# Graph layer with counted and gathered edges: 13 counted chunks to a step instead of 12, 22 gathered instead of 24

**Profiler page.** The page is one execution under the profiler, slowest core; times in us unless marked ns, Lnnn a source line. Parts: engine busy times, 40 slices in busy tenths (PEclk is TensorE's granted clock), DMA queues, the critical chain, the costliest instruction groups (busy, mean ns, idle before and its releaser), DMA issues.

```text
span 1547.7 us, 27755 instructions
## 1 busy us (share of the span) xinstructions
PE 1396.0 (90%) x8258; PEld 810.4 (52%) x8258; DVE 915.5 (59%) x1957; ACT 859.9 (56%) x1726; POOL 1140.3 (74%) x1181
## 2 busy tenths in 40 slices
PE   6667599999999999999999999999999999999996
PEld 5545155555555555555555555555555555555553
DVE  8987755655555555565656555555556565655552
ACT  4458556555555555556555555555655655555640
POOL 5772477777777777777777777777777777777775
PEclk9878799999999999999999999999999999999998
DMA  8117633333333333333333333333333333333332
GB/s 213 47 58 198 172 89 88 94 94 94 94 93 87 97 89 91 88 92 92 88 93 93 91 91 93 88 94 90 91 86 94 92 87 91 93 93 92 93 86 73
DMA packets 119510, 149.42 MB, mean 97 GB/s; under 512 B 21964, under 2 KB 101516, under 8 KB 119166
## 3 DMA queue, kind: packets, MB, share of 16 engines
q0 software_dynamic: 50256, 104.06, 26.6%
q1 hardware_dynamic: 69104, 43.57, 10.4%
HBM read 124.99 MB, written 22.56 MB: 95 GB/s over the span
## 4 chain that ended last, share of the span: by engine, by line
PE 50%; POOL 17%; DVE 12%; issue 10%; DMA 7%; ACT 3%; ACTq 0%; POOLq 0%; DVEq 0%; SPq 0%
PE bank L1428 26%; POOL XE L682 16%; PE bank L1419 12%; PE bank L1408 7%; DMA XE<-table,srci 6%; PE bank L1439 4%; DVE XE L1183 2%; DVE HB L932 2%; DVE XE L1178 1%; DVE XE L1177 1%; DVE XE L1163 1%; ACT XE L843 1%; DVE XE L1179 1%; DVE HB L921 1%; DVE XE L977 1%
## 5 line engine op out<-in xcount | busy, mean ns | idle before, releaser
L682 POOL DMA_INDIRECT XE<-table,srci x1047 | 1047.8, 1001 | 359.4 <-issue 292.5
L843 ACT CAST XE<-bank 128x462 f32 (+1 forms) x1548 | 769.1, 579 | 572.3 <-PE bank L1419 571.6
L1428 PE MATMUL bank<-HB,XE 128*128 128x387 bf16 x4214 | 862.4, 327 | 1.0 <-ACT XE L843 1.0
L1428 PEld LDWEIGHTS bank<-HB,XE 128*128 128x128 bf16 x4214 | 409.6, 97 | 286.0 <-ACT XE L843 1.3
L1163 DVE TENSOR_SCALAR XE<-XE,rel 128x1372 bf16<-128x1372 f16 x516 | 304.6, 597 | 268.0 <-PE bank L1419 265.7
L1419 PE MATMUL bank<-XE 128*128 128x462 bf16 (+1 forms) x1548 | 397.3, 358 | 23.7 <-DVE XE L1163 20.3
L1408 PE MATMUL bank<-XE 128*128 128x387 bf16 x1047 | 342.6, 327 | 62.5 <-DMA XE<-table,srci 24.5
L1419 PEld LDWEIGHTS bank<-XE 128*128 128x128 bf16 x1548 | 144.2, 97 | 170.0 <-DVE XE L1163 36.9
L1177 DVE COPY XE<-bank 128x129 f32<-128x129 f32 x131 | 37.9, 289 | 291.1 <-PE bank L1408 280.7
L1408 PEld LDWEIGHTS bank<-XE 128*128 128x128 bf16 x1047 | 101.3, 97 | 183.1 <-issue 68.2
L1148 DVE TENSOR_TENSOR XE<-bank,rel 128x1536 bf16<-128x1536 f32 x88 | 152.7, 1735 | 0.0
(11 more groups left out here) (155 smaller groups left out, 460.1 us busy)
## 6 DMA issues: line engine op xcount, KB each, us to landing
XE<-table,srci POOLq DMA_INDIRECT x1047, 2.7
XE<-in_x SPq DMA_DIRECT2D x97, 64.0 KB
XE<-own_rows SPq DMA_DIRECT2D x97, 64.0 KB
out_nodes<-XE SPq DMA_DIRECT2D x97, 64.0 KB, 1.9
table<-HB SPq DMA_DIRECT2D x4, 1358.0 KB, 12.1
XE<-in_x SPq DMA_DIRECT2D x6, 896.0 KB, 10.8
own_rows<-XE SPq DMA_DIRECT2D x5, 896.0 KB, 3.8
table<-HB SPq DMA_DIRECT2D x6, 388.0 KB, 8.4
```

The source lines that it names most:

```text
L682: pool.indirect_dma_start(G[:, n % SLOTS, :], None, table3[:, :], bass.IndirectOffsetOnAxis(ap=srci[:, c0 + j:c0 + j + 1], axis=0)).then_i ...
L843: A_.copy(A[s % 2][:, h0:h1, bass.ds(column, W14)], BUILD[i][:, 0:(h1 - h0) * W14].rearrange("p (h w) -> p h w", w=W14)).then_inc(counts_m ...
L1428: last = T.matmul(DENSE[s % 2][:, 0:3 * (D + 1)], A[s % 2][:, h, :], H3[:, h, 0:3 * (D + 1)], start=(h == 0), stop=(h == HI - 1), skip_gro ...
```

**Timings so far.**

| | before |
|---|---|
| median of three runs | 1552.96 us (1548.91 to 1556.37) |
| the profiled execution: its time, its span | 1549.64 us, 1547.7 us |
| TensorE matmul (PE) busy | 1396.0 us, 90% |
| GpSimd (POOL) busy | 1140.3 us, 74% |
| VectorE (DVE), ScalarE (ACT) busy | 915.5 us, 859.9 us |
| gathers (L682) | 1047 |
| dense matmuls (L1428), build matmuls (L1419) | 4214, 1548 |

**Task.**

```python
h = relu(layernorm(x))
norm = max(degree(dst), 1) ** -0.5
msg = concat([h[dst], h[src]], -1) @ W.T + b          # one message per edge
msg = (norm[src] * norm[dst])[:, None] * msg
out = x + segment_sum(msg, dst, 12500)
```

**Patch.** Groups have 11 gathered chunks, the block has 13 counted chunks, and the first group keeps 12. That makes 44 steps of 35 chunks and a last group of 11 (before: 43 steps of 36 and a last group of 3): 991 gathers, 572 builds of three matmuls each, 44 dense passes. A block of 13 chunks can reach past 128 node columns, so a row of A is 136 columns wide and the dense matmul reads its first 128. A takes more room, and the buffers behind it move up. One range check more is made.

```diff
-    GR = 12
-    GP = 12
+    GR = 11
+    FIRST = 12
+    GP = 13
@@
-    LAST_OFF = P - W14
+    PITCH = P + 8
+    LAST_OFF = PITCH - W14
@@ def builds_of(r):
-        return [(s + 1, q) for q in ((0, 1, 2, 3, 4, 5, 6), (7, 8, 9, 10, 11))[i]]
+        return [(s + 1, q) for q in ((0, 1, 2, 3, 4, 5, 6), (7, 8, 9, 10, 11, 12))[i]]
@@ def build_slots(r):
-        return {12: range(12), 7: (0, 1, 3, 5, 7, 8, 10), 5: (0, 2, 3, 5, 7), 0: ()}[len(BUILDS[r])]
+        return {13: (0, 0, 1, 2, 3, 4, 5, 6, 7, 8, 9, 10, 11), 7: (0, 1, 3, 5, 6, 8, 10), 6: (0, 2, 4, 5, 7, 9), 0: ()}[len(BUILDS[r])]
@@ def dense_part(r, j):
-        return HI * m // n, HI * (m + 1) // n
+        return (HI * m // n, HI * (m + 1) // n) if j < GR else (0, 0)
@@
-        AW = HI * P // 2
+        AW = HI * PITCH // 2
-        A = [EX[:, i * AW:(i + 1) * AW].bitcast(bf16).rearrange("p (h c) -> p h c", c=P) for i in range(2)]
+        A = [XE[:, i * AW:(i + 1) * AW].bitcast(bf16).rearrange("p (h c) -> p h c", c=PITCH) for i in range(2)]
@@ def clear_edge(i):
-                    V.memset(A[i][:, :, CLEAR:P], 0.0).then_inc(a_clear, 1)
+                    V.memset(A[i][:, :, CLEAR:PITCH], 0.0).then_inc(a_clear, 1)
@@ def dense(s, h0, h1):
-                        last = T.matmul(DENSE[s % 2][:, 0:3 * (D + 1)], A[s % 2][:, h, :], H3[:, h, 0:3 * (D + 1)],
+                        last = T.matmul(DENSE[s % 2][:, 0:3 * (D + 1)], A[s % 2][:, h, 0:P], H3[:, h, 0:3 * (D + 1)],
```

More of the change, by code:

```diff
@@ L90, in gnn_layer @@
     K = NR * GR + GP
-    CS = N1 * GR
+    CS = N1 * FIRST
     S = (REAL_CH - CS) // K
@@ L94, in gnn_layer @@
     TAIL = [(c, min(GR, REAL_CH - c)) for c in range(CT, REAL_CH, GR)]
-    RG = [(GR * r, GR) for r in range(N1)]
+    RG = [(FIRST * r, FIRST) for r in range(N1)]
     RG += [(CS + K * s + GR * i, GR) for s in range(S) for i in range(NR)]
@@ L233, in gnn_layer @@
         passed = rel[:, 0:S * (GP + 1)].rearrange("p (s k) -> p s k", k=GP + 1)
-        AW = HI * P // 2
+        AW = HI * PITCH // 2
         A0_STORED = sum(1 for i in range(PASSES) if CUTS[i] * D < AW)
-        A = [EX[:, i * AW:(i + 1) * AW].bitcast(bf16).rearrange("p (h c) -> p h c", c=P) for i in range(2)]
-        carve = [0]
+        A = [XE[:, i * AW:(i + 1) * AW].bitcast(bf16).rearrange("p (h c) -> p h c", c=PITCH) for i in range(2)]
+        carve = [2 * AW - XW]
         def in_x(words):
@@ L248, in gnn_layer @@
         G = in_x(SLOTS * H3ROW // 2).bitcast(bf16).rearrange("p (j r) -> p j r", r=H3ROW)
-        OH = [in_x(GR * P // 2).bitcast(bf16).rearrange("p (j n) -> p j n", n=P) for _ in range(2)]
+        OH = [in_x(FIRST * P // 2).bitcast(bf16).rearrange("p (j n) -> p j n", n=P) for _ in range(2)]
         OHL = [in_x(GP * P // 2).bitcast(bf16).rearrange("p (j n) -> p j n", n=P) for _ in range(2)]
@@ L279, in gnn_layer @@
         a_first_i = sb("a_first_i", [P, 2], i32)
-        limits = sb("limits", [P, 4], f32)
-        outside = sb("outside", [P, 9], f32)
+        limits = sb("limits", [P, 5], f32)
+        outside = sb("outside", [P, 10], f32)
         flag = sb("flag", [1, 2], f32)
@@ L623, in _ @@
             pool.wait_ge(base_ready, 1)
-            U.tensor_tensor(rel2[:, 0:CS].rearrange("p (r k) -> p r k", k=GR), dstT[:, 0:CS].rearrange("p (r k) -> p r k", k=GR),
-                            base[:, 0:CS:GR].unsqueeze(2).broadcast_to([P, N1, GR]), ALU.subtract)
+            U.tensor_tensor(rel2[:, 0:CS].rearrange("p (r k) -> p r k", k=FIRST), dstT[:, 0:CS].rearrange("p (r k) -> p r k", k=FIRST),
+                            base[:, 0:CS:FIRST].unsqueeze(2).broadcast_to([P, N1, FIRST]), ALU.subtract)
             for i in range(NR):
@@ L660, in _ @@
             link(U.tensor_tensor(passed, passed, gaps, ALU.mult))
-            U.tensor_scalar(RB[:, 0:N1], base[:, 0:CS:GR], place[:, 0:1], None, ALU.add)
+            U.tensor_scalar(RB[:, 0:N1], base[:, 0:CS:FIRST], place[:, 0:1], None, ALU.add)
             RBs = RB[:, N1:N1 + S * (NR + 1)].rearrange("p (s i) -> p s i", i=NR + 1)
@@ L793, in check_places @@
                 act.wait_ge(act_step, 7)
-                A_.activation(w1, offs[:, :, GP - 1:GP], ACT.Relu, scale=-1.0, bias=limits[:, 3:4],
-                              accum_out=outside[:, 7:8]).then_inc(outside_ready, 1)
+                column(A_.activation(w1, offs[:, :, GP - 1:GP], ACT.Relu, scale=-1.0, bias=limits[:, 3:4],
+                                     accum_out=outside[:, 7:8]))
+                act.wait_ge(act_step, 8)
+                A_.activation(w1, offs[:, :, GP:GP + 1], ACT.Relu, bias=limits[:, 4:5],
+                              accum_out=outside[:, 8:9]).then_inc(outside_ready, 1)
             for u in range(NU + 1):
@@ L847, in _ @@
                     slots = build_slots(r)
-                    for j in range(GR):
+                    for j in range(FIRST):
                         for n in range(len(BUILDS[r])):
@@ L907, in _ @@
             V.memset(limits[:, 3:4], float(FIRST_OFF))
+            V.memset(limits[:, 4:5], -float(P))
             dve.wait_ge(consts, 5)
@@ L1029, in _ @@
                     dve.wait_ge(outside_ready, 1)
-                    link(V.tensor_reduce(outside[:, 8:9], outside[:, 0:8], AX.X, ALU.add))
+                    link(V.tensor_reduce(outside[:, 9:10], outside[:, 0:9], AX.X, ALU.add))
                     V.memset(rel2[P // 2:P, REAL_CH - 1:REAL_CH], FAR)
@@ L1337, in _ @@
                     pe.wait_ge(deg_ready, PAIRS)
-                    T.transpose(DEG[0:1, 0:P], outside[:, 8:9], ident[:, :]).then_inc(outside_turned, 1)
+                    T.transpose(DEG[0:1, 0:P], outside[:, 9:10], ident[:, :]).then_inc(outside_turned, 1)
             quick = flag_value(pe)
```

**Outcome.** Slower: a run takes 0.83% more time than it did.

The changed kernel takes 1565.67 us (median of four runs, 1565.48 to 1566.21) against 1553.12 us for the kernel before, run beside it: a ratio of 1.0083, with a 95% interval of 1.0058 to 1.0107. It is slower by some 12.5 us. The profiled execution has a span of 1563.4 us, where before had 1547.7 us: 15.7 us more.

The account below looks back on a forecast made before the run. TensorE was taken to bound the steps, GpSimd's gathers adding little; 1354 us before against 1371 after made 17 us more on 1553, less a little for pauses from late gathers not named so: 1566 us, between 1545 and 1582.

Parts of the forecast that it names:

- Gathers hold a step back by only some 0.4 us.: In the steps of the kernel before: waits of TensorE for late gathers add on average only some 0.4 us a step.
- TensorE's own step grows by about 0.25 us, the pauses where a turn ends staying as they are.: In each step: two gathered matmuls (0.17 us each) out, a build (0.58) in, 31.0 to 31.2 us, pauses unchanged.
- The terms of the sum: Whole kernel: 1354 us before; after, steps 1342, last step with tail about 27, one more build 2: 1371 us.
- The other side: Turn-end pauses are mostly the gathers' pace: step falls to 30.3 us, 44 steps end near 1530 us; faster had 0.13.

**Why the prediction was right, and where it was off.**

The prediction was 1566 us, slower; measured were 1565.67 us. Its main point held: TensorE, not GpSimd, sets the length of a step, and the change gives TensorE one step more. That the number fits to 0.3 us is luck, as the terms below show.

**The main cause.** A step costs TensorE a dense pass of 98 matmuls, some 16 us of its 31, however many chunks the step holds. The change takes two gathered chunks (a fetch and one matmul) out of a step, at 0.165 us of TensorE each, and puts in one counted chunk (a build of three matmuls), at 0.58 us: 35 chunks instead of 36 for a step that is no cheaper on TensorE, so 44 steps instead of 43. With groups of 11 gathered chunks alone, steps of 34, the kernel took 1566.0 us against 1545.5 us for the kernel before beside it; with the block of 13 alone, steps of 37, it took 1539.2 us. Per chunk a step costs 0.869 us before, 0.885 us after, 0.885 us with 11 alone and 0.860 us with 13 alone. The pitch of 136 columns alone moved the median by 2.3 us, and its profiled execution had steps of 31.20 us, against 31.28 before.

**"Gathers hold a step back by only some 0.4 us."** Right: with the fetches of the steps and the tail left out, the kernel before ran steps of 30.81 us instead of 31.28, so 0.47 us. The forecast had it from 31.4 less 31.0, both a little too long. GpSimd's rows alone, without a pause between gathers, look like those of the bound, and by them the change would have given 2.6 us a step; but the timeline of TensorE showed a whole step without a late fetch that was hardly shorter. Without fetches the changed kernel took 1561.8 us and the kernel before 1520.6 us: 41.3 us more, some 36 of them in the steps, against which the change saves most of the lateness of the fetches, 42 times 0.47 us in the steps and some 7 us at the end.

**"TensorE's own step grows by about 0.25 us, the pauses where a turn ends staying as they are."** This step failed, though its size is small. Without fetches the step grew by 0.12 us (30.81 to 30.93). One of the two pauses went away, because a build now stands behind the last gathered matmul of the first turn and fills the time in which VectorE sums the group. With that build put ahead of the matmul the step is 31.31 us instead of 30.98. The pause at the second turn's end kept its length of some 0.57 us, but its larger part is now the dense pass waiting 0.38 us for ScalarE's last copies. In return for the filled pause the builds wait more for ScalarE to empty their banks: TensorE's weight loads of builds stood 44 us for it in 1000 us, before 19 us.

**The terms of the sum.** The forecast added up differences and put them on the median of before. By the two profiled executions, the steps were to add 23 us (42 of 31.4 to 43 of 31.2) and added 18.6 (42 of 31.28 to 43 of 30.98). The 13th build ahead of the first step was to add 2 us; the first step came 4.1 us later, but 3.3 of them lie ahead of all the builds, in a first part that ended later, for a reason that stays open. The last step with its tail was to save 8 us and saved 7.0. So the sum of 17 us was 15.7 us in the profiles. The forecast then took about 4 us off for pauses that come with late gathers without being named so; no run shows such a term. It made the number fit because the median of before, 1553.12 us, lies 3.5 us above the profiled execution (1549.64 us) from which the differences were read.

**The other side.** That the pauses at the turns' ends are the fetches' pace in disguise, with steps of 30.3 us and an end near 1530 us, is refuted: without fetches these pauses stand in the trace of the kernel before as they did, behind VectorE's sum, 65 of them in 1000 us where there were 62 with fetches.

**What to carry to other kernels.**

An engine that never pauses need not be the one that sets the time. Look for a stretch of the other full engine without a late hand-over and see how much shorter it is: that, not the work saved on the busy engine, is what relief can give. Where a step has a fixed part, price each kind of item by what it adds to the step's limiting engine: dropping items that are cheap there (0.165 us beside an average of 0.87 us a chunk) only spreads the fixed part over fewer. And when a matmul waits for another engine to read its result out, put independent work behind the last matmul of the group, not ahead of it: the order alone was worth 0.33 us a step here.

**What the runs showed of the hardware.**

Reading a matmul's stationary 128 columns, adjacent ones, out of rows of 136 (272 bytes), and writing 14 columns of each row at that stride from ScalarE, cost no more than with rows of 128: 327 ns for the dense matmul and 577 ns for the copy by the profile, against 327 and 578.
The Trainium skill, "TensorE: Matmul & The Clock Gate", section "Back-to-back issue gap", also has a lower sustained spacing, about 131 ns at 512 columns, for a stream of weight loads and matmuls. This trace differs, and the measurement decides: its stream of such pairs runs at 165 ns with as few as 387 columns, at a granted clock of 1.00 (2.4 GHz).
